# Four graph layers on one core: adjacency rows turned by VectorE in 32x32 blocks and put together through DRAM

## The edit

All transposes of adjacency and exponentials move from TensorE to VectorE. `flip` turns the 32x32 blocks of a whole tile of 128 rows in one instruction, plus three small ones for the tail columns. `move` stores the tile of turned blocks (1408 KB, 11,264 bytes from each partition) to DRAM in one transfer, waits until it has landed, and fetches it back in eight strips, each for 32 partitions in pieces of 2816 bytes, so that the blocks lie as one turned tile; four strips make a half. ScalarE writes the high half of each (`split_hi_of`), VectorE the low half (`split_lo_of`) into a whole turned tile `pT`. There is one buffer of blocks and one of fetched columns; `pT` has two. Layer 3 turns the adjacency again and no longer loads stored halves.

x goes the same way: the normalised rows are stored in DRAM and loaded when needed (by GpSimd's queue), their 32x32 blocks are turned by VectorE, stored in four transfers and fetched before the next layer; only the first layer's x is still turned by TensorE. The first pass over the adjacency, which sums its rows, gets six buffers instead of two and comes after the weights and x. Counting the nonzero entries moves from layer 0 to layer 1. Four score banks replace three, and no bank is needed for turning. The products, their number and their order in sums stay.

```diff
+            def move(l, t, s):                                     # sync queue
+                sp.wait_ge(flipped, l * TILES + t + 1)
...
+                sp.dma_start(blocks_dram[s].rearrange("p g n -> p (g n)"), blocks_flat).then_inc(blocks_out, 16)
+                sp.wait_ge(blocks_out, 16 * (l * TILES + t + 1))
...
+                for h in range(2):
+                    at_least(sp, half_lo[h], l * TILES + t)
...
+                    for g in range(GROUPS):
+                        rows_g = blocks_dram[s, 2 * h * SQ:(2 * h + 2) * SQ, g, :].rearrange("(i q) n -> q i n", i=2)
+                        sp.dma_start(columns[g * SQ:(g + 1) * SQ, 2 * h:2 * h + 2, :, :].rearrange("p i k n -> p i (k n)"), rows_g)\
+                            .then_inc(moved[h], 16)
...
+                def body(t, s, l=l):
+                    move(l, t, s)
+                    if not (isinstance(t, int) and t >= LAST):
+                        load(l, t + 2, s)
...
+                        store_turned(l, t - BEHIND, (s - BEHIND) % 2)
...
-                def turn_group(t, s, g):                           # TensorE
...
-                    for n, k in enumerate(blocks(g)):
-                        last = nc.tensor.transpose(b[:, n * P:(n + 1) * P], arow[:, s, k * P:(k + 1) * P], ident[:, :])
...
+                def aggregate(t, s, l=l):
...
+                    for h in range(2):
+                        pe.wait_ge(half_lo[h], l * TILES + t + 1)
+                    for k in range(TILES):
...
+                            last = nc.tensor.matmul(out_bank[s][:, :], pT[:, s, ph * TILES + k, :], v16[:, k, vh, :],
+                                                    start=(k == 0 and ph + vh == 0), stop=(k == TILES - 1))
...
+                def split_hi_of(t, s, l=l):                        # ScalarE
...
+                    at_least(act, used, l * TILES + t - 1)
+                    for h in range(2):
+                        act.wait_ge(moved[h], (l * TILES + t + 1) * MOVED)
+                        nc.scalar.activation(half_of_pT(s, h), columns[:, 2 * h:2 * h + 2, :, :], ACT.Copy, scale=factor)\
+                            .then_inc(half_hi[h], 1)
...
+            def flip(l, t, s):                                     # VectorE
...
+                at_least(dve, blocks_out, (l * TILES + t) * 16)
...
+                nc.vector.transpose(blocks[:, :, 0:TILES - 1, :].rearrange("p g k n -> p k g n"),
+                                    arow[:, s, 0:MAIN].rearrange("p (k g n) -> p k g n", g=GROUPS, n=SQ))
...
+                def rows(t, s, l=l):                               # VectorE
...
+                    if is_attention[l] and not is_tail(t):
+                        for c in range(CHUNKS):
+                            if c == 0 and not first:
+                                update(t - 1, 1 - s)
+                            take_scores(t + 1, 1 - s, c)
+                            if c == 2 and not last:
+                                query_low(t + 2, s)
+                            if c in (1, 2):
+                                split_lo_of(t, s, (c - 1,))
+                            if c:
+                                chunk_max(t + 1, 1 - s, c - 1)
+                            if not first:
+                                if c == 3:
+                                    normalise(t - 1, 1 - s)
+                                if c == 4:
+                                    flip_x(t - 1, 1 - s)
+                        chunk_max(t + 1, 1 - s, CHUNKS - 1)
+                        row_max(t + 1, 1 - s)
+                        flip(l, t + 1, 1 - s)
+                        if l == 1 and not last:
+                            nonzero(t + 2, s)
+                        return
...
+                    if not last:
+                        flip(l, t + 2, s)
+                    if not is_tail(t):
+                        split_lo_of(t + 1, 1 - s)
+                    if not first:
+                        update(t - 1, 1 - s)
+                        normalise(t - 1, 1 - s)
+                        if l == 0:
+                            flip_x(t - 1, 1 - s)
```

More of the change, by code:

```diff
@@ L53, with is_tail @@
 RSQRT_D = float(D) ** -0.5
-FIRST, LAST = 2, TILES - 2
-PRESTAGED = 4
+FIRST, LOOP_END, LAST = 4, TILES - 4, TILES - 2
 TAIL_COPIES = (0, 32, 64)
-X_LOADS = 1 + len(TAIL_COPIES)
-def loaded(t, s):
-    return (t - s) * 8 + 16 * (len(TAIL_COPIES) if isinstance(t, int) and t == TILES - 1 else 1)
+SUM_SLOTS = 6
+SQ = 32
+PROJECTED = TILES // 3
+SUMMED_AT = (7, 14)
+GROUPS = P // SQ
+X_RING = 5
+X_EARLY = 13
+MOVES = 4
+def is_tail(t):
+    return isinstance(t, int) and t == TILES - 1
 def width(c):
     return min(512, N - 512 * c)
-def blocks(g):
-    return range(4 * g, min(4 * g + 4, TILES))
 def at_least(engine, semaphore, value):
@@ L174, in graph_layers @@
[L174 to L181, removed]
+                 m16[:, :, :, :].rearrange("p h k n -> p (h k n)").bitcast(F32)]
+        blocks_flat = blocks[:, :, :, :].rearrange("p g k n -> p (g k n)")
+        columns_flat = columns[:, :, :, :].rearrange("p g k n -> p (g k n)")
@@ new lines, in graph_layers, with x_group, x_first @@
+        pT_whole = pT[:, :, :, :].rearrange("p s b n -> p (s b n)").bitcast(F32)
+        X_FIRST = (5, 5, 10)
+        def x_group(g):
+            where = (blocks_flat, columns_flat, pT_whole)[g]
+            return where[:, 0:X_FIRST[g] * D].rearrange("p (t n) -> p t n", t=X_FIRST[g])
+        def x_first(t):
+            for g, many in enumerate(X_FIRST):
+                if t < many:
+                    return x_group(g)[:, t, :]
+                t -= many
+            return xr[:, t, :]
@@ L214, in graph_layers @@
         job_taken = sem("job_taken")
+        centred = sem("centred")
         bounds_set = sem("bounds_set")
@@ L275, in graph_layers @@
-        L = [Layer(l) for l in LAYERS]
-        block = ctx.enter_context(nc.Block())
[L279 to L285, removed]
+        pads_zero = sem("pads_zero")
+        flip_taken = sem("flip_taken")
+        w16_in = sem("w16_in")
@@ new lines, in graph_layers @@
+        m16_in = sem("m16_in")
+        x_back = [sem(f"x_back{r}") for r in range(X_RING)]
+        a_in = [sem(f"a_in{s}") for s in range(2)]
+        flipped = sem("flipped")
+        half_hi = [sem(f"half_hi{h}") for h in range(2)]
+        half_lo = [sem(f"half_lo{h}") for h in range(2)]
+        third_lo = [sem(f"third_lo{h}") for h in range(2)]
+        counted = sem("counted")
+        blocks_out = sem("blocks_out")
+        moved = [sem(f"moved{h}") for h in range(2)]
+        flip_due = sem("flip_due")
@@ new lines, in graph_layers @@
+        exps_done = sem("exps_done")
+        norm_step = [sem(f"norm_step{l}") for l in LAYERS]
+        var_ready = sem("var_ready")
+        rstd_ready = sem("rstd_ready")
+        row_done = sem("row_done")
+        dotted = sem("dotted")
+        x_flipped = sem("x_flipped")
+        xt_out = [sem(f"xt_out{s}") for s in range(2)]
+        xn_out = [sem(f"xn_out{s}") for s in range(2)]
+        xr_in = [sem(f"xr_in{s}") for s in range(2)]
+        XR_TAIL = 16 * len(TAIL_COPIES)
+        A_TAIL = 16 * len(TAIL_COPIES)
@@ L294, in _ @@
             sp.dma_start(bcol[:, 1, :], bk2.rearrange("(k p) -> p k", p=P), allow_slow_non_contiguous=True).then_inc(small_in, 16)
+            for i, w in ((WK1, wk1), (WQ2, wq2), (WK2, wk2), (WQ1, wq1), (WV2, wv2), (W0, w0), (WV1, wv1), (W3, w3)):
+                sp.dma_start(slot3(i), w.rearrange("(k p) n -> p k n", p=P)).then_inc(w_in[i], 16)
+            first = 0
+            for g, many in enumerate(X_FIRST):
+                sp.dma_start(x_group(g), x[first * P:(first + many) * P, :].rearrange("(t p) n -> p t n", p=P))\
+                    .then_inc(x_in[g], 16)
+                first += many
@@ L417, in _, with load @@
-            sp.wait_ge(out_stored, 16 * TILES)
+                    sp.dma_start(sum_slot(i), adj[t * P:(t + 1) * P, :]).then_inc(a0_in[i], 16)
+            for t in range(TILES):
+                first_pass(t)
+            sp.wait_ge(split_lo, len(SPLIT_ORDER))
+            sp.dma_start(m16[:, :, :, :].rearrange("p h k n -> p (h k n)"), split_dram[STORED[M1]]).then_inc(m16_in, 16)
+            def load(l, t, s):
+                rows = TAIL if is_tail(t) else P
+                row0 = t * P if isinstance(t, int) else sp.snap(t * P)
+                if isinstance(t, int) and t < 2:
+                    if l == 0:
+                        sp.wait_ge(summed_abs, TILES if t else TILES - 3)
+                        sp.wait_ge(summed, TILES if t else TILES - 3)
+                    else:
+                        sp.wait_ge(flipped, l * TILES - 1 + t)
+                else:
+                    sp.wait_ge(flipped, l * TILES + t - 1)
+                for p0 in TAIL_COPIES if rows == TAIL else (0,):
+                    sp.dma_start(arow[p0:p0 + rows, s, 0:N], adj[bass.ds(row0, rows), :]).then_inc(a_in[s], 16)
@@ L478, in _ @@
+            for s in range(2):
```

(71 more changed lines are left out.)

1118 lines of the change are left out of this document (501 added, 617 removed).

## The program it belongs to

```python
# x [2708, 512], adj [2708, 2708], float32
def L0(x, adj, W, b):                        # layer 0: normalised adjacency
    dis = (adj.sum(1) + 1e-8) ** -0.5
    return (dis[:, None] * adj * dis[None, :]) @ x @ W.T + b
def L1(x, A, W_Q, W_K, W_V):                 # layer 1: attention, scores times adjacency
    s = (x @ W_Q) @ (x @ W_K).T * A / sqrt(512)
    return softmax(s, axis=1) @ (x @ W_V)
def L2(x, A, Wq, bq, Wk, bk, Wv, bv):        # layer 2: attention, adjacency added twice
    q, k, v = x @ Wq.T + bq, x @ Wk.T + bk, x @ Wv.T + bv
    return softmax(q @ k.T / sqrt(512) + A + A, axis=-1) @ v
def L3(x, A, deg, W, b):                     # layer 3: mean over neighbours
    a = deg ** -0.5 * (A + eye(n)) * deg ** -0.5
    return relu((a @ x + x) @ W + b)
deg = maximum((adj != 0).sum(-1), 1)
for f in (L0, L1, L2, L3):
    x = layernorm(x + f(x, adj, ...))
```

## The kernel as it stood

| | before |
|---|---|
| time, median of 3 | 2519.12 us |
| time of the profiled execution, its span | 2522.46 us, 2520.3 us |
| PE (TensorE) busy | 2423.3 us (96%) |
| DVE (VectorE) busy | 1247.0 us (49%) |
| ACT (ScalarE) busy | 594.2 us (24%) |
| DMA moved | 214.01 MB, mean 85 GB/s |
| product with the turned tile, L592 | 966.3 us and 304.1 us busy |
| scores, L619 | 631.1 us busy |
| turning the adjacency, L571 | 224.1 us busy |
| turning x, L539 | 53.6 us busy |
| chunk maximum, DVE, 128x512, L1028 | 677 ns each |
| low half, DVE, 128x512, L984 | 686 ns each |

### One profiled run, no edit

The page is one execution under the profiler, slowest core; times in us unless marked ns, Lnnn a source line. Parts: engine busy times, 40 slices in busy tenths (PEclk is TensorE's granted clock), DMA queues, the critical chain, the costliest instruction groups (busy, mean ns, idle before and its releaser), DMA issues.

```text
span 2520.3 us, 37993 instructions
## 1 busy us (share of the span) xinstructions
PE 2423.3 (96%) x13948; PEld 1308.2 (52%) x13948; DVE 1247.0 (49%) x2254; ACT 594.2 (24%) x943; POOL 111.1 (4%) x193
## 2 busy tenths in 40 slices
PE   7197999999999999999999999999999999999998
PEld 4043555555555555555555555555555555544443
DVE  3886666664444444444444445555555554433323
ACT  2584222223222212222223222222222222300000
POOL 0110000002000000000001000000000000100000
PEclk9598999999999999999999999999999999999999
DMA  8674555541111111111111011111111111023332
GB/s 301 251 262 136 177 168 170 173 145 63 40 45 44 42 37 44 44 38 38 44 49 45 17 45 45 44 44 37 42 44 44 33 42 57 0 87 121 132 111 95
DMA packets 73917, 214.01 MB, mean 85 GB/s; under 512 B 6810, under 2 KB 40602, under 8 KB 67026
## 3 DMA queue, kind: packets, MB, share of 16 engines
q1 hardware_dynamic: 73150, 208.12, 24.8%
q0 software_dynamic: 720, 5.24, 0.5%
HBM read 170.83 MB, written 42.51 MB: 85 GB/s over the span
## 4 chain that ended last, share of the span: by engine, by line
PE 79%; issue 13%; DVE 4%; DMA 2%; ACT 0%; POOL 0%; SPq 0%; POOLq 0%; DVEq 0%
PE bank L592 36%; PE bank L619 24%; PE bank L571 6%; PE bank L553 6%; PE bank L602 5%; DMA arow<-in_adj 2%; DVE deg L856 2%; PE bank L501 1%; PE bank L539 1%; DMA v<-in_L_gnn_Wk 1%; DVE v L967 0%; DVE xmax L905 0%; PE bank L494 0%; DVE w L896 0%; DVE pT L896 0%
## 5 line engine op out<-in xcount | busy, mean ns | idle before, releaser
L592 PE MATMUL bank<-v,pT 128*128 128x512 f16 x4224 | 966.3, 380 | 3.6 <-DVE v L967 2.1
L592 PEld LDWEIGHTS bank<-v,pT 128*128 128x128 f16 x4224 | 413.7, 98 | 434.0 <-issue 3.3
L619 PE MATMUL bank<-xT,qT 128*128 128x512 f16 (+1 forms) x3168 | 631.1, 354 | 0.5 <-DVE qT L1005 0.5
L619 PEld LDWEIGHTS bank<-xT,qT 128*128 128x128 f16 x3168 | 293.2, 98 | 293.4 <-DVE qT L1005 1.0
L592 PE MATMUL bank<-v,arow 128*128 128x512 f16 x1408 | 304.1, 379 | 0.0
L984 DVE SCALAR_TENSOR_TENSOR pT<-bank,pT 128x512 f16<-128x512 f32 (+1 forms) x264 | 169.5, 642 | 223.8 <-ACT pT L751 223.8
L751 ACT ACTIVATE pT<-bank 128x512 f16<-128x512 f32 (+1 forms) x264 | 148.2, 561 | 555.2 <-PE bank L571 555.2
L553 PE MATMUL bank<-w,xT 128*128 128x512 f16 x1056 | 244.4, 382 | 9.5 <-DVE xT L955 9.0
L571 PE MATMUL bank<-ident,arow 128*128 128x128 f32 x1452 | 224.1, 273 | 11.7 <-DVE pT L984 10.8
L592 PEld LDWEIGHTS bank<-v,arow 128*128 128x128 f16 x1408 | 137.8, 98 | 166.1
L571 PEld LDWEIGHTS bank<-ident,arow 128*128 128x128 f32 x1452 | 180.8, 141 | 80.5 <-DVE pT L984 11.3
(11 more groups left out here) (129 smaller groups left out, 1224.3 us busy)
## 6 DMA issues: line engine op xcount, KB each, us to landing
arow<-in_adj SPq DMA_DIRECT2D x63, 768.0 KB, 4.2
arow<-in_adj SPq DMA_DIRECT2D x63, 586.0 KB, 3.8
arow<-turned_adjacency SPq DMA_DIRECT2D x22, 1408.0 KB, 6.2
arow<-in_adj SPq DMA_DIRECT2D x21, 1354.0 KB, 6.5
turned_adjacency<-pT SPq DMA_DIRECT2D x110, 256.0 KB, 2.5
xrow<-in_x SPq DMA_DIRECT2D x1, 5376.0 KB
out_x<-xrow SPq DMA_DIRECT2D x21, 256.0 KB
split_weights<-pT POOLq DMA_DIRECT2D x3, 1024.0 KB, 4.1
```

The costliest lines, as they stand in the source:

```text
L592: last = nc.tensor.matmul(out_bank[s][:, :], left, v16[:, k, vh, :], start=(k == 0 and ph + vh == 0), stop=(k == TILES - 1))
L619: last = nc.tensor.matmul(score_bank[c % 3][:, 0:w], qT[:, s, qh, k, :], xT[:, xh, k, 512 * c:512 * c + w], start=(n == 0), stop=(n == 3 * ...
```

## Timing with the edit

Slower: a run takes 4.4% more time than it did.

The changed kernel takes 2629.5 us, the median of 4 runs (2627.8 to 2630.7), beside 2518.2 us for the kernel before on the same chip: ratio 1.0442, interval 1.0424 to 1.046. It is 111 us slower, and 11.5 us above the 2618 us that were forecast.

What follows compares the result with a forecast made beforehand. TensorE bounded nearly everything before; afterwards a loop was to bound layers 1 and 2, DMA time layers 0 and 3. Sum: 2519 + 57 + 20 + 57 - 35 = about 2618 us, range 2420 to 2830.

Steps and rivals of the forecast that it cites:

- layers 1 and 2 bound by a loop of 34 us a tile: Layers 1 and 2: one tile's columns to the next's take 34 us, about 1.3 us more for each of 44 tiles, +57 us.
- layer 0 short of DMA time, 16.5 us a tile: Layer 0: about 5 MB a tile through DMA makes a tile 16.5 us instead of 15.6, +20 us.
- layer 3 likewise, 16.5 us a tile: Layer 3: DMA time makes a tile 16.5 us instead of 13.9 with halves ready from DRAM, +57 us.
- first pass ends earlier, with six buffers: First pass: with six buffers it ends about 35 us earlier, as TensorE is busy only 68 us of its 120.
- first tile of each layer, turning of x, the end: Layer starts: TensorE's turning of x mostly vanishes, each first tile waits for a whole loop, together about zero.
- the trim: Layers 0 and 3: 5 MB at 271 GB/s is 18 us a tile, at best some 15; 16.5 was taken.
- the 6.2 us of another kind of transfer: Loop of layers 1 and 2: the store of 1408 KB was estimated at 6.2 us.
- the 1 us for handoffs: Loop of layers 1 and 2: handoffs were estimated to add 1 us to the 34 us.
- the 29.2 us that came from taking away the old turning's busy time: Layers 1 and 2: without turning on TensorE a tile could fall from 32.6 to 29.2 us.
- The faster outcome: Quicker store or strips, or VectorE's part 10 us: layers 1 and 2 gain 136 us, about 2370 us total; faster's chance 0.28.

## Review

### Why the time came out near the forecast, and which of its terms were wrong

**The main cause.** The kernel became slower because layers 0 and 3, whose products need TensorE for 14 us a tile, now move too many bytes for that time through the DMA engines: a store and a fetch of 1408 KB each, a load of 1354 KB, and x, by these sizes 5.1 MB a tile in layer 0. There the engines are 0.88 busy at 277 GB/s, and a steady tile takes 18.2 us; a store that lands in 4.8 us in layer 1 takes 11.0, with the load issued 3.4 us ahead of it. An estimate from share times tile: the engines work 16.0 us a tile, 2 us more than TensorE, and stand idle for the other 2.2 us (with VectorE's update put first 0.91 of 17.2 us, with a second block buffer besides and the store ahead of the fetch 0.80 of 20.8 us: 15.7 and 16.6 us). With the adjacency loads of these two layers cut to 256 of 2708 columns, and each instruction and wait left in place, the kernel took 2498.9 us instead of 2629.5, 0.6% less than before the change, and TensorE was busy 233 of 240 us in layer 0. With layer 3 turning nothing it took 2565.3 us: the turning that layer 3 did not do before costs 64 us, 23 ahead of its first tile and 40 in its rows. The order of instructions is a smaller part: with VectorE's update first and the flip right behind the low half in layers 0 and 3 it took 2594.0 us, 35 less.

Point by point, with the changes of the span between the starts of the instructions that take the products:

| step of the prediction | forecast, us | measured, us |
|---|---|---|
| layers 1 and 2 bound by a loop of 34 us a tile | +57 | -17 (30.6 and 31.8 us a tile) |
| layer 0 short of DMA time, 16.5 us a tile | +20 | +27 (17.6) |
| layer 3 likewise, 16.5 us a tile | +57 | +40 (15.7) |
| first pass ends earlier, with six buffers | -35 | +26 |
| first tile of each layer, turning of x, the end | 0 | +32 |
| sum | +99 | +109 |

**Right: layers 0 and 3 are short of DMA time.** The forecast took 5 MB per tile at 271 GB/s, and trimmed the 18 us of that to 16.5. By the sizes of the transfers it is 5.1 MB in layer 0 and, without x's turning, 4.8 MB in layer 3, at 277 and 294 GB/s; steady tiles took 18.2 and 16.6 us. The mechanism was right, and the two terms together, +77, are close to the +68 measured. For layer 0 that is in part luck: the trim had no row behind it, and the 15.6 us that a tile took before came from dividing 344 us by 22, where the window holds 21 steps of 16.3 us. With the right base the trimmed tile would have cost 4 us in all, not 20.

**Wrong in size: the loop of layers 1 and 2.** The chain of strips, high half, VectorE, exponential, flip and store exists, but one turn in layer 2 measured 5.2 + 1.4 + 14.05 + 3.0 + 3.35 + 4.9 = 31.9 us, not 34. The store took 4.9 us, where the 6.2 us of another kind of transfer (a load of 1408 KB in the kernel before) had been put in, and the 1 us for handoffs is inside the other terms. In layer 1 VectorE's part is shorter and the loop measured 30.4 us, level with TensorE, which is busy 497 of 500 us, and the loss that the loop was to cause is a gain of 22 us. With normalisation taken off VectorE's part of the loop the kernel took 2614.4 us: layer 1 then ran at TensorE's 30.15 us a tile. Its floor is thus 30 us; the 29.2 us that came from taking away the old turning's busy time was too low.

**Wrong: the first pass.** It was said to end 35 us earlier with six buffers, since TensorE was busy for only 68 us of its 120. It ended at 185.7 us, before at 187. Four of the buffers held x until GpSimd had staged it, which took from 84.3 to 118.3 us; the sync queue's loads waited 78 us for that, and twenty of the 22 row sums came after 121 us, at VectorE's pace of about 2.9 us each. The same window of the kernel before has VectorE busy for 102 of the 120 us: with VectorE's work unchanged at most 18 us were to be had. Free buffers are no gain when they aren't free yet, or another engine sets the pace. Then came three turns of store and fetch ahead of layer 0's first update, at 256.3 us instead of 230.1.

**Wrong: "together about zero" for first tiles and the turning of x.** The way into layer 3 cost 23 us more, because in the kernel before its halves lay ready in DRAM; with layer 3 turning nothing, the passage from layer 2's last tile to its first took 82.7 us, as before the change (82.9). The ways into layers 1 and 2 did come out near zero, -1.3 and +4.0 us.

So the total was off by 10 us, because layers 1 and 2 came out 74 us too dear (57 forecast, a gain of 17) and the first pass with the way into layer 3 84 us too cheap (61 and 23); the other terms nearly cancel. That the total came so near is luck: two errors of this size happened to face each other.

**The faster outcome.** The story that the prediction gave it, layers 1 and 2 at TensorE's pace and layers 0 and 3 at break-even, came true in layer 1 only. The store did land quicker there (4.8 us instead of 6.2), the strips did not (5.2 us in layer 2 instead of 5); layers 0 and 3 decided against it.

**What stays open.** In layers 0 and 3 the waits and the bytes are entangled, since fewer bytes also shorten the loop that runs there from a fetch over both halves, the update and the flip to the store and the next fetch: 36.9 us for two tiles, of which the store is 11.35, more than twice its 4.9 us in layer 2. The runs show that fewer bytes remove the loss and that another order removes a quarter as much; a second block buffer, tried with a queue order that made the tile one serial turn (2751.8 us), did not tell how much of the rest a wait is. With that order the store, ahead of the load, landed in 6.0 us; no run put the load behind the store and left the rest as it was.

### What to carry to other kernels

A transpose taken from a busy engine and given to the memory path has to be priced per stage: layer 1, with 30 us of TensorE's work per tile, hid the 2.9 MB of store and fetch, and layers 0 and 3, with 14 us, did not. Add up the bytes of each stage, divide by the rate that the same trace shows in a crowded stretch (here 270 to 295 GB/s), and expect a transfer that shares the engines to land late: the store took 11.0 us behind a load, 4.8 us alone. Before buffers are counted as a gain, look at every engine's busy time in the stretch, not only at that of the one you want to feed. A result that another stage has been handing over for free, as layer 3's halves were, is a cost in full when that stage makes it again.

### What the runs showed of the hardware

For the same bytes the shape of a transfer set its rate. In two stretches of layer 1 in the changed kernel, first the store of 128 partitions and then the strips to 32 partitions each (length, busy per engine, clock, DMA share, GB/s):

```profile
1171.00:1174.00 3.00, 3.00 (x16) 1.35 (x14) 2.90 (x6) 0.00 (x0) 0.00 (x0) 1.00 1.01 424
...
1177.00:1182.00 5.00, 5.00 (x61) 3.70 (x60) 0.70 (x2) 1.38 (x1) 0.00 (x0) 1.00 1.08 241
```

Both keep the DMA engines fully busy, the store at 424 GB/s, the strips at 241. From 1178.79 us on, the adjacency load and x's stores are in flight too; in the strips alone, from 1176 to 1178.7 us, it was 254 GB/s. The Trainium skill, page "SBUF — State Buffer", section "Door 1: The DMA port swizzle (why `[64,N]` ≈ `[32,N]`)", says that 32 partitions reach 8 of 16 ports, and gives 189 GB/s for them beside 328 for 128 partitions, each at 1 MiB; the direction agrees, but strips and store differ here in direction and piece size too, several strips are in flight at once, and no run took these apart. Fetched in four transfers to 128 partitions instead, the same bytes came at 100 GB/s with the engines 0.26 busy, and the kernel took 3617.5 us.

TensorE can run slower behind an idle stretch. In layer 0 it stood still for 4.7 us and then took 15.57 us for the 64 products that took 13.97 a tile earlier, behind 3.9 us of idling. Windows of its first products and of the rest:

```profile
422.00:424.00 2.00, 1.77 (x5) 0.71 (x6) 1.73 (x4) 0.00 (x0) 0.03 (x1) 0.52 0.52 220
424.00:426.00 2.00, 2.00 (x8) 0.71 (x7) 1.19 (x3) 0.00 (x0) 0.72 (x2) 0.63 0.12 27
426.00:436.00 10.00, 10.00 (x48) 4.58 (x47) 5.23 (x8) 1.47 (x1) 0.95 (x2) 1.00 1.02 278
```

The granted clock is 0.52 and 0.63 in the first 4 us, near the lower level of 1.2 GHz, then full at 2.4. The product still ends at 437.8 us, and the next starts only at 440.9, when VectorE's low half and update release it, so here these 1.6 us come off TensorE's idle time and not off the loop.
